# Exponentials of one tile between the bends, and sums two slots behind, in a nine-layer graph attention kernel

## The edit

ScalarE takes the exponential of a tile in a step of its own, 625 columns wide where it was 1,250: the first behind the first bend of the next pair, the second behind the second. LAG goes from 4 to 2, so TensorE adds each tile, and ScalarE copies the sums of a group, two slots sooner after the subtractions.

```diff
@@ ScalarE, for each pair
                     if pair[0] - LAG in GROUP_ENDS:
                         hold_sums(pair[0] - LAG)
+                    exp(pair[0:1])
                     for n in after[1:2]:
                         bend(n)
                     if pair[0] - LAG + 1 in GROUP_ENDS:
                         hold_sums(pair[0] - LAG + 1)
-                    exp(pair)
+                    if pair[1:2]:
+                        exp(pair[1:2])
@@
-LAG = 4
+LAG = 2
```

## The program it belongs to

```python
def _gat_conv(x, src, dst, W, a_src, a_dst, b, n):
    h = x @ W
    al_s = h @ a_src
    al_d = h @ a_dst
    e = jax.nn.leaky_relu(al_s[src] + al_d[dst], NEG_SLOPE)
    m = jax.ops.segment_max(e, dst, num_segments=n)
    ex = jnp.exp(e - m[dst])
    denom = jax.ops.segment_sum(ex, dst, num_segments=n)
    alpha = ex / (denom[dst] + EPS)
    out = jax.ops.segment_sum(alpha[:, None] * h[src], dst, num_segments=n)
    return out + b
...
for i in range(9):
    h = jax.nn.relu(_gat_conv(h, src, dst, conv_W[i], conv_att_src[i], conv_att_dst[i], conv_b[i], n))
```

## The kernel as it stood

| | us |
|---|---|
| median of 3 runs (2616.30 to 2625.68) | 2625.66 |
| the profiled execution's own time | 2616.39 |
| its span | 2614.7 |
| TensorE matmul busy | 2146.1 (82%) |
| VectorE busy | 2075.3 (79%) |
| ScalarE busy | 2001.6 (77%) |
| GpSimd busy | 355.9 (14%) |

### Profiler output for the unedited kernel

How to read it: one execution, slowest core, us unless ns; L and a number is a source line. 1 busy time by engine, 2 the same in 40 slices (tenths; PEclk the granted TensorE clock), 3 DMA queues, 4 the chain that set the end, 5 groups by cost and what they waited for, 6 DMA issues and landing times.

```text
span 2614.7 us, 44681 instructions
## 1 busy us (share of the span) xinstructions
PE 2146.1 (82%) x16033; PEld 1883.5 (72%) x16033; DVE 2075.3 (79%) x3272; ACT 2001.6 (77%) x2795; POOL 355.9 (14%) x703
## 2 busy tenths in 40 slices
PE   0677745788988988898898899889889888988997
PEld 0444423678878877887788788778778878877885
DVE  2999954799888878887887898799689878978642
ACT  0799932767878877887887788788778887877884
POOL 0000003111112111111211111120111121111100
PEclk9999966899999999999999999999999999999998
DMA  3000010000000000000000000000000000000000
GB/s 116 0 0 0 0 29 1 1 1 1 1 2 1 1 2 1 1 2 2 1 1 2 1 1 1 2 1 1 2 1 1 1 2 1 1 1 9 11 21 16
DMA packets 19303, 15.97 MB, mean 6 GB/s; under 512 B 3763, under 2 KB 18712, under 8 KB 19032
## 3 DMA queue, kind: packets, MB, share of 16 engines
q1 hardware_dynamic: 19016, 13.08, 1.8%
q0 software_dynamic: 96, 0.32, 0.0%
HBM read 11.56 MB, written 6.00 MB: 7 GB/s over the span
## 4 chain that ended last, share of the span: by engine, by line
PE 36%; issue 20%; DVE 15%; ACT 7%; POOL 7%; DMA 0%; SPq 0%; DVEq 0%; POOLq 0%; ACTq 0%
PE psum L1902 23%; DVE ring L1719 8%; DVE largest L1696 6%; PE psum L1883 6%; ACT psum L2081 3%; PE psum L1793 2%; ACT ring L2088 2%; PE psum L1784 1%; PE psum L1778 1%; DVE peak L1704 1%; POOL node_major L1569 1%; PE psum L1853 1%; PE psum L1862 1%; POOL dst_cols L1606 1%; POOL dst_cols L1596 1%
## 5 line engine op out<-in xcount | busy, mean ns | idle before, releaser
L1902 PE MATMUL psum<-hidden,ring 125*125 125x129 f32 x11250 | 1518.9, 282 | 36.5 <-ACT held_sums L2105 31.0
L1902 PEld LDWEIGHTS psum<-hidden,ring 125*125 125x125 f32 x11250 | 1363.7, 192 | 112.9 <-issue 48.6
L1719 DVE SCALAR_TENSOR_TENSOR ring<-psum,counts 125x625 f32<-125x625 f32 x1125 | 867.3, 803 | 378.8 <-PE psum L1883 374.6
L2081 ACT ACTIVATE psum<-drop_row,al_drop 125x625 f32<-125x625 f32 x1125 | 849.4, 784 | 344.8 <-DVE ring L1719 341.6
L1696 DVE SCALAR_TENSOR_TENSOR largest<-counts,al_tiny,largest 125x625 f32<-125x625 int8 (+1 forms) x738 | 867.1, 1176 | 33.4 <-ACT al_tiny L2016 25.5
L2088 ACT ACTIVATE ring<-ring 125x1250 f32<-125x1250 f32 x563 | 694.8, 1234 | 0.9 <-DVE ring L1719 0.8
L1883 PE MATMUL psum<-dst_rows,src_rows 125*125 125x512 bf16 x2250 | 497.4, 303 | 44.4 <-ACT psum L2081 42.6
L1883 PEld LDWEIGHTS psum<-dst_rows,src_rows 125*125 125x125 bf16 x2250 | 272.8, 138 | 66.9 <-ACT psum L2081 51.9
L393 PE MATMUL psum<-code_hot,lane_hot 128*125 128x500 bf16 x628 | 198.7, 440 | 67.6 <-DVE code_hot L339 67.6
L393 PEld LDWEIGHTS psum<-code_hot,lane_hot 128*125 128x125 bf16 x628 | 120.6, 192 | 145.6 <-DVE code_hot L339 112.9
L429 ACT ACTIVATE counts<-sums 125x500 int16 (+2 forms) x157 | 169.7, 1081 | 17.5
(11 more groups left out here) (151 smaller groups left out, 1135.4 us busy)
## 6 DMA issues: line engine op xcount, KB each, us to landing
windows_d<-packed_d SPq DMA_DIRECT2D x1, 4084.0 KB
hidden<-in_x SPq DMA_DIRECT2D x10, 312.5 KB
out<-hidden SPq DMA_DIRECT2D x5, 312.5 KB
all_firsts<-firsts_d SPq DMA_DIRECT2D x1, 664.1 KB
weights<-in_L_gnn_conv_W SPq DMA_DIRECT2D x1, 576.0 KB, 6.9
att<-in_L_gnn_conv_att_src SPq DMA_DIRECT2D x1, 576.0 KB, 7.9
att<-in_L_gnn_conv_att_dst SPq DMA_DIRECT2D x1, 576.0 KB, 8.4
layer_weights<-in_L_gnn_conv_W SPq DMA_DIRECT2D x9, 64.0 KB, 1.8
```

The lines of the kernel that those rows point to most:

```text
L1719: nc.vector.scalar_tensor_tensor(out=ring[0:LANES, n % RING, :], in0=bent(n), scalar=0.0, in1=counts[:, t, chunk_columns(c)], op0=ALU.min, ...
L1902: last = nc.tensor.matmul(sums(i), ring[0:LANES, n % RING, LANES * i:LANES * (i + 1)], hidden[0:LANES, l % 2, t, :], start=first and i % 3 ...
L2081: nc.scalar.activation(bent(n), drop_row[:, G % ROWS_KEPT, :], ACT.Relu, bias=al_drop[:, l % 2, t, 0:1]).then_inc(bent_ready, 1)
```

## On the chip

New time over old: 1.0105, so slower.

The changed kernel takes 2650.97 us (median; 2650.51 to 2653.42) where the kernel before takes 2625.67 us: a ratio of 1.0105, with a 95% interval of 1.0079 to 1.0130. It is slower by 25 us. The span of its profiled execution is 2649.2 us, 34.5 us over that of before. These are a single execution of each, and that of before, 2616.39 us, lies at the low end of its four (2616.30 to 2628.14), so this difference is rougher than the medians'.

A forecast was written before the change was run, and what follows sets the result against it. TensorE was taken to set the pace where few maxima fall, VectorE where more do, with ScalarE waiting. 2625.7 + 30 (second bend) + 7 (held groups) - 2 (lag) = 2661 us; predicted 2660, between 2615 and 2718.

The forecast's parts named there:

- The place of the second bend: In pairs paced by TensorE, an exponential before the second bend uses up 0.52 us of slack: 42 us at most, counted 30.
- what was taken off for hiding: In the pairs paced by TensorE, some of the 42 us loss hides in later waits, so 30 is counted.
- The width: On ScalarE, two narrow exponentials add some 0.17 us a pair, up to 95 us, costing nothing where it waits for VectorE.
- The lag: In TensorE's sums, a lag of two finds exponentials done about when asked, and saves some 2 us at the end.
- The group endings: Where sums wait for a held group, the second bend is late by one more exponential: 5 to 10 us, summed as 7.
- The way to the other side: On ScalarE, the first exponential fills gaps before late second masks, winning 65 us, about 2596 us; faster by over 0.5%: 0.15.

## Looking back

### Why the prediction was right, and which terms of it were not

The change makes the kernel slower by 25 us (ratio 1.0105, 1.0079 to 1.0130). The cause is on ScalarE: exponentials of one tile between the two bends of the next pair make the second bend late for the subtraction that needs it. The subtractions that start within 0.1 us of their second bend's end, and so waited for it, rose from 42 to 169 of 561. The shorter lag has no part in it: with the lag of four put back the kernel took 2650.48 us, ratio 1.0106 (1.0089 to 1.0123).

Two things make that bend late. The order: with each exponential cut to 568 of its 625 columns, which gives ScalarE its time back, the kernel took 2638.55 us, ratio 1.0065 (1.0053 to 1.0078), with the exponentials between the bends, and 2620.69 us, 0.9997 (0.9984 to 1.0010), with them behind both. The added time of narrower exponentials: with two of one tile behind both bends, and nothing else changed, it took 2637.13 us, ratio 1.0065 (1.0048 to 1.0081). Both together cost 1.0106; multiplied they would be 1.0130, with an uncertainty of some 0.002 of its own, so the times do not show whether they share a part of the loss.

The prediction was 2660 us, slower; the direction and the place of the loss are right, the sum behind it is only partly so.

**The place of the second bend.** The prediction said that an exponential of 0.6 to 0.7 us ahead of the second bend uses up the 0.52 us between the bend's end and the subtraction that needs it, and adds 0.1 to 0.2 us to each of the 281 pairs paced by TensorE, 30 us in all. The mechanism is the one that the trace shows. These are the second bend and its subtraction in the changed kernel (timeline, start and duration):

```profile
1614.72 0.77 ACT L2081 ACTIVATE psum<-drop_row,al_drop 125x625 f32<-125x625 f32 x1
...
1615.54 0.48 PE L1883 MATMUL psum<-dst_rows,src_rows 125*125 125x512 bf16 x2
```

The bend ends at 1615.49 and the subtraction starts at 1615.54. As a term for the order alone, 30 us is too large: it cost 18 us with ScalarE's time held as before. The mis-sized factor is the time added to a pair. A pair is timed here from its first subtraction to that of the next pair. In the profiled executions 17.2 of the 17.5 us that the order cost the pairs fell in the 281 that were shortest in the kernel before, so the pairs were well chosen, but that is 0.06 us a pair where 0.15 had been put, or 0.11 with what was taken off for hiding. With whole exponentials between the bends and the lag of four, these pairs lost 31.5 us against the former kernel, 0.11 us each. So the forecast of 30 us fits the order and the added width together, while the prediction priced the order alone; that the two errors met is luck.

**The width.** The prediction found the added time of two narrower exponentials, 0.17 us a pair and up to 95 us of ScalarE, and gave it no term, on the ground that it costs nothing where ScalarE waits for VectorE. That is the step that missed. The added time was smaller, 0.091 us a pair or 51 us, since the next instruction starts before the one ahead of it ends; but it reached the end, in two ways.

Between the bends it lies in the way of the second bend. There a whole exponential takes 0.613 us from start to start and one of 568 columns 0.566, and in the 514 pairs in which both kernels had the full clock the whole ones cost 21.8 us more. One exponential's 0.047 us in each of these pairs would be 24 us, an estimate. In such pairs the order alone cost 13.2 us, the width alone, behind both bends, 4.4 us, and both together 33.6 us. So at full clock the added time costs little behind the bends, as the prediction had it, and much between them.

Behind both bends the loss went mostly with TensorE's clock. With two exponentials of one tile there, 12.8 of the 17.1 us that the pairs lost fell in the 49 of 562 pairs in which that kernel or the former one was granted the lower level (1.2 GHz). It had the lower level 24 us longer than the former kernel in these pairs, worth up to 12 us of TensorE's work. At one such place 18 matmuls of additions took 3.57 us where they had taken 2.20, behind a wait of TensorE for GpSimd that was 2.12 us long in both kernels; what made the clock fall in one of them only is not shown. The changed kernel does not show this cost: its four executions were granted 0.955 to 0.958, much as the former kernel's (0.955 to 0.957 in seven), where those with the narrow exponentials behind both bends were granted 0.949 to 0.954, and 32.7 of the 35.4 us that its pairs lost fell in pairs at full clock. These splits by pairs come from one profiled execution of each kernel.

ScalarE's 327 us of waits for masks are an average and do not say how often it is behind. In the kernel before, the first bend of a pair started over 0.1 us after its mask's end, that is, behind ScalarE's own work, in 13% of the pairs shorter than 2.95 us and in 41% of those from 2.95 to 3.4 us. With the two narrow exponentials behind both bends it was 29% and 46%.

A page of the Trainium skill bears on the price of the split. "ScalarE: Activation LUTs", section "What ACT_TABLE_LOAD costs", puts an activation with immediate scale and bias at 186 ns and 0.833 ns an element, each operand read from a column at some 93 ns more, and the overlap of two activations back to back at some 93 ns. The trace agrees: (1,235 - 714) ns over 625 columns is 0.83 ns, by duration the fixed part is 714 - 521 = 193 ns, and by starts one more exponential cost 91 ns. By the page's figures the split adds 186 - 93 = 93 ns a pair, 52 us in all, an estimate; 51 us were measured. The figure of about 0.3 us for an activation in its section "Rules for kernel authors" is for one with its bias in a column, as the bends have it, and not for these exponentials; a bend of 0.79 us is 0.27 us over its 521 ns for 625 columns.

**The lag.** The prediction said that the sums with a lag of two would find their exponential about when TensorE asks, and that the lag gains 2 us. With a lag of four put back the ratio was 1.0106, with two 1.0105: no difference that can be seen. That holds only for exponentials of one tile between the bends. With one exponential of two tiles behind both bends a lag of two took 2818.69 us (ratio 1.0747), and with two of one tile behind both it took 2684.26 us (1.0232), both by waits of additions for exponentials. At a lag of two, the narrow exponentials and the new place are each an improvement; at a lag of four, where additions hardly wait for exponentials, the new place only delays the bends.

**The group endings.** Some 7 us were counted for waits where sums are copied. TensorE's waits for these copies in the additions were 31.0 us before and 29.7 us after for the late groups, and 5.3 and 9.1 us for the early ones. That is 2.5 us more in all; a larger loss at the group endings is not shown.

**The way to the other side.** The prediction's strongest rival was that an exponential fills ScalarE's gap where the second mask comes late, and wins 65 us. ScalarE's waits for masks fell by 30 us, from 341.6 to 311.3, but it had 49 us more to do, and with a lag of four the place between the bends was the slower one both with whole exponentials and with 568 columns.

A caution on reading: grouped by their length in the kernel before, the 142 pairs under 2.95 us lost 40 us after the change, and the 59 over 5 us gained 32. With a lag of four and all else as in the change the same groups show +9 and -4, at the same total. The shift of two slots moves the copies of sums to other pairs, so a table by pair tells the place of the loss only between kernels of the same lag.

### What to carry to other kernels

Two tiles in one instruction save its fixed part, and an engine that is idle for 18% of a stretch (410 of 500 us busy) can still lose by splitting them: look at whether the waits and the added work lie in the same pairs, and compare the granted clock of the two kernels before a small loss is put down to the engine that was changed. Ahead of a step that another engine waits for, measure its slack pair by pair over the whole trace and count the pairs in which a delay uses it up; one timeline shows only one of them. A shorter distance between producer and consumer has to gain something by itself (an earlier follow-up, a freed buffer) to be worth an order that serves it; here every follow-up stood at a fixed slot, and nothing was gained.

### What the hardware showed that was not expected

The distance from start to start is less than an activation's duration: 0.613 us for an exponential of 625 columns that lasts 0.71 us, and 1.135 us for one of 1,250 that lasts 1.235. A bend of the same 625 columns, with its bias from a column of SBUF and its output in PSUM, took 0.706 us from start to start, 0.093 us more than the exponential. No run here separates the bias from the place. With two narrow exponentials behind both bends, and 51 us more for ScalarE, TensorE had the lower level of its clock 24 us longer in the layers' pairs than in the kernel before.
